# Sixteen blocks of rows in place of two phases in a sparse graph layer on eight cores

## The chip, the cores and the metric

The kernel runs on all 8 cores of one Trainium2 chip. The time is that of the slowest core, in microseconds of the device. Each core computes 1024 of the 8192 output rows; the cores exchange nothing. The engines are named as in the profile: PE is TensorE, DVE is VectorE, ACT is ScalarE, POOL is GpSimd, SP is SyncE.

## The reference

```python
def _L0_gnn_ref(x, adjacency, W, b):
    a_hat = adjacency + jnp.eye(adjacency.shape[0], dtype=adjacency.dtype)
    dinv = jnp.sum(a_hat, axis=1) ** (-0.5)
    a_norm = dinv[:, None] * a_hat * dinv[None, :]
    support = x @ W.T + b
    return a_norm @ support
x = _layernorm(x + _L0_gnn_ref(x, adj, W, b), axis=-1)
```

`x` is 8192 x 128 and `adj` 8192 x 8192, both float32. An entry of `adj` off the diagonal is nonzero with a chance of 0.000244141; the diagonal is nonzero. The 1024 output rows of a core need, of all other rows j, only those whose columns in the core's share hold a nonzero: such a row is called marked here. Of the 7168 other rows some 22% are marked (1 - exp(-1024 x 0.000244) = 0.22). Of a marked row j the core needs the whole row of `adj` (8192 values, 32 KB), for its sum and so for dinv[j], its row of `x`, and its 1024 entries in the core's share.

## The kernel before

**Phase 1** reads the core's share of all other rows transposed, `table[:, 0:1024]`, in 28 loads of 1 MB on SP's queue (`load`, L265), two tiles of 128 rows each. ACT takes the absolute sum of every row (L418), DVE turns it into marks (`mark`, L478 to L486) and adds the loads up into `own_sum` (`add`, L471 and L474), PE ranks the marked rows with two small bf16 matmuls a load (L657, L659), and POOL scatters the row numbers, 128 at a time, by their rank into `row_list` in memory (L333, 56 times). What is marked comes out as one dense list.

**Between the phases** the list is read back (L270 to L278 on SP), turned into row numbers for gathers (`places`, L493 and L495), the core's own block of `adj` is read and added up, the degrees of the own rows come from 8 matmuls with a column of ones (L689), POOL takes their root (L382), and DVE makes the base of the output (L557 to L567).

**Phase 2** takes the list in groups of 128 marked rows: 13 groups at 1599 rows, each nested in an `If` on the length of the list. POOL gathers a group's rows of `table` (L342) and, in H = 4 parts of 2048 columns, its rows of `adj` (L353) into a ring of three groups. DVE sums columns 0 to 959 of a part (`add_part`, L572), ACT the other 1088 (`add`, L432). PE turns the rows of `x` over (L706), ACT copies them (L439), PE multiplies them by W (L710), DVE adds the bias (L576). DVE then makes the degree, POOL its root (L396), DVE scales the support (L593), and PE adds the group into the output banks by 8 matmuls (`multiply`, L699). Before the groups, PE puts the base into the banks (L719) and adds the own block in 64 matmuls (L699 with `own_block`).

**The end** is the layer norm out of the output banks by DVE, ACT and POOL (L610 to L636) and four stores (L293). Ahead of the last multiplications PE runs three matmuls of 512 columns whose result nobody reads (WARM, L739).

A matmul of float32 operands stands in the trace as two records, so L739 x6 are three matmuls, and L699 x192 are 96.

Of the kernel before, what the change touches and what calls it, by code (L numbers as in the profile page):

```python
# [7 lines left out]
F32 = mybir.dt.float32  # L8
BF16 = mybir.dt.bfloat16
I32 = mybir.dt.int32  # L10
# [10 lines left out]

# [7 lines left out]
TILES = REST // P  # L42
B = 2
BATCHES = TILES // B
OWN_BATCHES = OT // B
CRING = 4
H = 4
HALF = N // H
GRING = 2
EARLY = 1 + GRING  # L50
EARLY_BATCHES = 8
EARLY_TAKEN = BATCHES - 4
TRING = 4
TABLE = OWN + F
ENTRY = 16
V_COLS = 960
PARTS = 2 * H + 1
SKIP = 16384
# [3 lines left out]
WARM = 3  # L62

def build_program():
    nc = bass.Bass("TRN2", target_bir_lowering=False)
    rest = nc.dram_tensor("rest", [REST * H, HALF], F32, kind="ExternalInput").ap()
    table = nc.dram_tensor("table", [REST + 1, TABLE], F32, kind="ExternalInput").ap()
# [5 lines left out]
    row_list = nc.dram_tensor("row_list", [REST, ENTRY], I32, kind="Internal").ap()  # L74
    list_rows = row_list.rearrange("(g q) e -> g (q e)", q=P)

    with ExitStack() as ctx:
# [6 lines left out]
        def bank(name, n=1):  # L84
            return ctx.enter_context(nc.psum_tensor(name, [P, n * BANK], F32))

        a_ring = sb("a_ring", [P, (1 + GRING) * H, HALF])
        c_ring = sb("c_ring", [P, CRING, B, OWN])
        own_block = sb("own_block", [P, OT, OWN])
        t_ring = sb("t_ring", [P, (1 + TRING) * TABLE])  # L90
        own_sum = sb("own_sum", [P, B, OWN])
        own_support = sb("own_support", [P, OT, F])
        base = sb("base", [P, OT, F])
        w_t = sb("w_t_sb", [P, F])
# [4 lines left out]
        zero = sb("zero", [P, 1], BF16)  # L99
        one = sb("one", [P, 1])  # L100
        neg_half = sb("neg_half", [P, OT])
        col_abs = sb("col_abs", [P, TILES])
        marks = sb("marks", [P, TILES], BF16)
        marked = sb("marked", [P, TILES + 1], BF16)
        skip = sb("skip", [P, TILES])
        rank_at = sb("rank_at", [P, TILES], U32)
        count = sb("count", [P, 1], I32)
        early_count = sb("early_count", [P, 1], I32)
        early_table_at = sb("early_table_at", [P, EARLY], U32)
        early_rest_at = sb("early_rest_at", [P, H, EARLY], U32)  # L110
        table_at = sb("table_at", [P, TILES], U32)
        rest_at = sb("rest_at", [P, H, TILES], U32)
        x_t = sb("x_t", [P, P])
        support = sb("support", [P, 2, F])
        last_support = sb("last_support", [P, F])
        parts = sb("parts", [P, TILES, PARTS])
        deg = sb("deg", [P, TILES])
        dinv = sb("dinv", [P, TILES])
# [8 lines left out]
        shift = sb("shift", [P, OT])  # L127

        list_buf = t_ring[0:TILES, EARLY * TABLE:EARLY * TABLE + P * ENTRY].bitcast(I32)
        own_x_t = c_ring[:, 0, 0]

        row_entry = own_support[:].rearrange("p r f -> p (r f)")[:, 0:TILES * ENTRY].bitcast(I32)\
            .rearrange("p (k e) -> p k e", e=ENTRY)
        early_f = x_t[0:EARLY]
        list_f = x_t[0:TILES]

        ps_out = bank("ps_out", PAIRS)
        ps_rank = [bank("ps_rank0"), bank("ps_rank1")]  # L140
        ps_turn = bank("ps_turn")
        ps_sup = bank("ps_sup")
        ps_own_deg, ps_count = ps_rank[0], ps_rank[1]
        ps_own_sup = [ps_sup, ps_rank[1]]

        def unused(k):

            return ps_out[:, (k % 2) * OWN:(k % 2 + 1) * OWN]
# [3 lines left out]
        c_in = [sem(f"c_in{k}") for k in range(CRING)]  # L152
        own_in = [sem(f"own_in{k}") for k in range(OWN_BATCHES)]
        a_in = [sem(f"a_in{k}") for k in range((1 + GRING) * H)]
        t_in = [sem(f"t_in{k}") for k in range(1 + TRING)]
        list_filled = sem("list_filled")
        list_cleared = sem("list_cleared")
        scattered = sem("scattered")
        list_in = sem("list_in")
        early_in = sem("early_in")  # L160
# [3 lines left out]
        own_turned = sem("own_turned")  # L164
        own_copied = sem("own_copied")
        found = sem("found")
        last_found = sem("last_found")
        mark_ready = sem("mark_ready")
        marked_ready = sem("marked_ready")
# [3 lines left out]
        counted = sem("counted")  # L173
        count_ready = sem("count_ready")
        early_counted = sem("early_counted")
        early_count_ready = sem("early_count_ready")
        early_float = sem("early_float")
        early_turned = sem("early_turned")
        early_at_ready = sem("early_at_ready")
        list_float = sem("list_float")  # L180
        list_turned = sem("list_turned")
        at_ready = sem("at_ready")
        own_sup_done = sem("own_sup_done")
        own_sup_ready = sem("own_sup_ready")
        own_added = sem("own_added")
        own_joined = sem("own_joined")
        own_summed = sem("own_summed")
        own_deg_ready = sem("own_deg_ready")
        own_dinv_ready = sem("own_dinv_ready")
        own_s_ready = sem("own_s_ready")  # L190
# [10 lines left out]
        last_v_summed = sem("last_v_summed")  # L201
        last_a_summed = sem("last_a_summed")
        last_deg_ready = sem("last_deg_ready")
        last_dinv_ready = sem("last_dinv_ready")
        last_s_ready = sem("last_s_ready")
        out_done = sem("out_done")
        own_scales = sem("own_scales")
        x_scaled = sem("x_scaled")
        base_ready = sem("base_ready")
        shift_ready = sem("shift_ready")  # L210
# [9 lines left out]
        def loaded(b):  # L220

            return c_in[b % CRING], (b // CRING + 1) * 16

        def a_place(g, h):
            return (0 if g == 0 else 1 + (g - 1) % GRING) * H + h

        def t_place(g):
            return 0 if g == 0 else 1 + (g - 1) % TRING

        def a_landed(g, h):
            return a_in[a_place(g, h)], (1 if g == 0 else (g - 1) // GRING + 1) * 16

        def a_part(g, h):
            return a_ring[:, a_place(g, h)]

        def t_landed(g):
            return t_in[t_place(g)], (1 if g == 0 else (g - 1) // TRING + 1) * 16

        def t_row(g):  # L240
            return t_ring[:, t_place(g) * TABLE:(t_place(g) + 1) * TABLE]
# [5 lines left out]
        def groups(eng, length, body, g=1):  # L247

            if g < TILES:
                with eng.If(length > g * P):  # L250
                    body(g)
                    groups(eng, length, body, g + 1)

        def list_length(eng):
            eng.wait_ge(count_ready, 1)
            return eng.value_load(count[0:1, 0:1])

        @block.sync
        def _(sp):
            def load(b):  # L260
                if b >= CRING:

                    sp.wait_ge(found, (b - CRING + 1) * B)
                    sp.wait_ge(own_added, b - CRING + 1)
                sp.dma_start(c_ring[:, b % CRING],  # L265
                             table[b * B * P:(b + 1) * B * P, 0:OWN].rearrange("(k p) i -> p k i", p=P))\
                  .then_inc(c_in[b % CRING], 16)

            def load_own(b):
                sp.dma_start(own_block[:, b * B:(b + 1) * B],  # L270
                             own_cols[b * B * P:(b + 1) * B * P].rearrange("(k p) i -> p k i", p=P))\
                  .then_inc(own_in[b], 16)

            for b in range(BATCHES):
                load(b)
                if b == CRING - 2:
                    sp.wait_ge(list_filled, 1)
                    sp.dma_start(list_rows, list_buf).then_inc(list_cleared, 16)  # L278
            for b in range(OWN_BATCHES):
                load_own(b)  # L280
            sp.dma_start(base[:], x_own.rearrange("(r p) f -> p r f", p=P)).then_inc(base_in, 16)
            sp.dma_start(w_t[:], w_t_in).then_inc(const_in, 16)
            sp.dma_start(bias[:], b_in.to_broadcast([P, F])).then_inc(const_in, 16)

            sp.wait_ge(early_float, 1)
            sp.wait_ge(scattered, TILES * 16)
            sp.dma_start(list_buf, list_rows).then_inc(list_in, 16)
            for q in range(PAIRS):
                if q < PAIRS - 1:
                    sp.wait_ge(normed_a, q + 1)  # L290
                else:
                    sp.wait_ge(normed_v, 1)
                sp.dma_start(out[q * 2 * P:(q + 1) * 2 * P].rearrange("(r p) f -> p r f", p=P),  # L293
                             base[:, 2 * q:2 * q + 2]).then_inc(stored, 16)
            sp.wait_ge(stored, PAIRS * 16)

        @block.gpsimd
        def _(pool):
            nc.gpsimd.memset(list_buf, REST).then_inc(list_filled, 1)
            nc.gpsimd.memset(ident[:], 0.0).then_inc(pre_set, 1)  # L300
            nc.gpsimd.memset(ones[:], 1.0).then_inc(pre_set, 1)
            nc.gpsimd.memset(marked[:, 0:1], 0.0).then_inc(const_set, 1)
            nc.gpsimd.memset(neg_half[:], -0.5).then_inc(const_set, 1)
            nc.gpsimd.memset(zero[:], 0.0).then_inc(const_set, 1)
# [33 lines left out]
            def gather_table(g, table_at):  # L338
                if g >= 1 + TRING:

                    pool.wait_ge(multiplied, g - TRING)
# [426 lines left out]
```

## Time and profile before

| | |
|---|---|
| median of 3 runs | 359.41 us (358.48 to 361.07) |
| span of the profiled execution, slowest core (core 7) | 358.1 us |
| spans of cores 0 to 7 | 357.2, 352.7, 341.5, 352.6, 355.0, 353.6, 354.6, 358.1 us |
| busy: PE, DVE, ACT, POOL | 27%, 49%, 44%, 52% of the span |
| moved by DMA | 96.15 MB, mean 268 GB/s |

The span runs from the first to the last instruction of one core; the runs' time is slightly above it. The busy shares are means over stages that differ: in phase 1 DVE, ACT and POOL all work beside the loads; in phase 2 the gathers run and the engines wait for them in turn. In the rows further down "us" is the start from the beginning of the span unless a busy time is meant.

### The profile page before, as it was taken

How to read it: one execution, taken by the hardware profiler on the slowest of the kernel's cores; microseconds unless marked ns; L12 is line 12 of the kernel's file. 1: busy time of each engine (PE TensorE's matmuls, PEld its weight loads, DVE VectorE, ACT ScalarE, POOL GpSimd, SP SyncE). 2: the span in 40 equal slices, each digit the busy share in tenths (PEclk: the TensorE clock that was granted, in tenths of full speed). 3: DMA queues.
4: the chain of work that ended last, by engine and by line, in shares of the span. 5: the costliest groups of instructions: out<-in, count | busy, mean ns of one | idle time of the engine just before them, and what ended most of it. 6: DMA issues, size and time to landing. Idle time of an engine off the chain costs nothing.

```text
span 358.1 us, 2865 instructions; the slowest of 8 cores (341.5 to 358.1 us)
## 1 busy us (share of the span) xinstructions
PE 97.6 (27%) x493; PEld 82.4 (23%) x493; DVE 175.4 (49%) x312; ACT 156.0 (44%) x255; POOL 187.0 (52%) x161
## 2 busy tenths in 40 slices
PE   0010110010110630015974325124043152351640
PEld 0000000000000630004964314224043042241420
DVE  0998879879789400127324343334343433434360
ACT  0899857657550100022424644254354442543620
POOL 9759896069888877781605534433434445200030
PEclk9999999999999999999995555565665555555685
DMA  6999999999999000599999999999999999996201
GB/s 156 322 279 306 319 297 323 326 320 321 311 312 292 10 2 2 151 303 327 323 335 332 337 332 337 338 319 342 327 336 339 329 334 338 309 331 259 105 14 46
DMA packets 22471, 96.15 MB, mean 268 GB/s; under 512 B 3773, under 2 KB 6077, under 8 KB 15933
## 3 DMA queue, kind: packets, MB, share of 16 engines
q0 software_dynamic: 11184, 60.22, 50.9%
q1 hardware_dynamic: 11260, 35.65, 31.9%
q14 instruction: 21, 0.17, 0.1%
q8 instruction: 6, 0.10, 0.1%
HBM read 96.89 MB, written 1.44 MB: 275 GB/s over the span
## 4 chain that ended last, share of the span: by engine, by line
DMA 59%; issue 15%; DVE 8%; PE 6%; ACT 6%; POOL 3%; SPq 1%; POOLq 1%; DVEq 0%; ACTq 0%
DMA a_ring<-rest,rest_at 37%; DMA c_ring<-table 16%; DMA own_block<-own_cols 6%; PE ps_out L699 5%; ACT ps_out L418 4%; DVE own_sum L474 3%; DVE parts L572 2%; POOL a_ring L353 2%; ACT a_ring L423 2%; PE ps_out L719 1%; SPq L270 1%; POOL own_dinv L382 0%; DVE base L567 0%; DVE own_sum L534 0%; DVE stats L610 0%
## 5 line engine op out<-in xcount | busy, mean ns | idle before, releaser
L333 POOL DMA_INDIRECT row_list<-own_support,rank_at x56 | 94.5, 1688 | 26.6 <-issue 13.5
L572 DVE TENSOR_REDUCE parts<-a_ring 128x1 f32<-128x960 f32 x52 | 59.4, 1151 | 73.0 <-DMA a_ring<-rest,rest_at 61.3
L353 POOL DMA_INDIRECT a_ring<-rest,rest_at x44 | 43.8, 995 | 85.1 <-ACT a_ring L432 71.4
L432 ACT ACTIVATE a_ring<-a_ring 128x1088 f32<-128x1088 f32 x52 | 57.6, 1108 | 32.0 <-DMA a_ring<-rest,rest_at 31.6
L699 PE MATMUL ps_out<-support,t_ring 128*128 128x128 f32 x192 | 43.0, 415 | 91.2 <-DVE support L593 91.2
L418 ACT ACTIVATE ps_out<-c_ring 128x1024 f32<-128x1024 f32 x55 | 55.9, 1016 | 24.5 <-DMA c_ring<-table 23.4
L474 DVE TENSOR_TENSOR own_sum<-own_sum,c_ring 128x2048 f32<-128x2048 f32 x27 | 61.9, 2293 | 9.3 <-DMA c_ring<-table 9.0
L699 PEld LDWEIGHTS ps_out<-support,t_ring 128*128 128x128 f32 x192 | 40.2, 318 | 93.7 <-issue 93.7
L432 ACT ACT_TABLE_LOAD x13 | 16.7, 1283 | 47.1 <-DMA a_ring<-rest,rest_at 35.1
L657 PE MATMUL ps_rank<-marks,before 128*128 128x2 bf16 x28 | 4.6, 163 | 92.7 <-DVE marks L478 92.7
L439 ACT COPY x_t<-ps_turn 128x128 f32<-128x128 f32 x13 | 3.5, 265 | 58.2 <-issue 33.0
L657 PEld LDWEIGHTS ps_rank<-marks,before 128*128 128x128 bf16 x28 | 2.9, 104 | 94.3 <-issue 94.3
L396 POOL TENSOR_TENSOR dinv<-deg,neg_half 128x1 f32<-128x1 f32 x12 | 6.9, 574 | 21.8 <-DVE deg L589 21.6
L593 DVE TENSOR_SCALAR support<-support,dinv 128x128 f32<-128x128 f32 x12 | 3.4, 286 | 25.6 <-POOL dinv L396 25.6
L699 PE MATMUL ps_out<-own_support,own_block 128*128 128x128 f32 x128 | 14.5, 276 | 0.0
L699 PEld LDWEIGHTS ps_out<-own_support,own_block 128*128 128x128 f32 x128 | 14.4, 192 | 0.1
L542 DVE TENSOR_TENSOR own_support<-ps_sup,bias 128x512 f32<-128x512 f32 x1 | 0.7, 691 | 24.6 <-DMA row_list<-own_support,rank_at 24.6
L471 DVE COPY own_sum<-c_ring 128x2048 f32<-128x2048 f32 x1 | 7.2, 7162 | 9.7 <-DMA c_ring<-table 9.7
L342 POOL DMA_INDIRECT t_ring<-table,table_at x10 | 10.4, 1036 | 1.8 <-issue 1.8
L423 ACT CAST a_ring<-zero 128x2048 f32<-128x2048 bf16 x6 | 11.3, 1880 | 0.0
L710 PE MATMUL ps_sup<-w_t_sb,x_t 128*128 128x128 f32 x26 | 8.4, 420 | 8.5 <-ACT x_t L439 7.3
L318 POOL MEMSET a_ring<- 128x2048 f32 x6 | 10.5, 1795 | 0.0
(87 smaller groups left out, 155.7 us busy)
## 6 DMA issues: line engine op xcount, KB each, us to landing
c_ring<-table SPq DMA_DIRECT2D x28, 1024.0 KB
own_block<-own_cols SPq DMA_DIRECT2D x4, 1024.0 KB, 20.0
row_list<-own_support,rank_at POOLq DMA_INDIRECT x56
a_ring<-rest,rest_at POOLq DMA_INDIRECT x44, 26.7
base<-x_own SPq DMA_DIRECT2D x1, 512.0 KB, 21.3
out<-base SPq DMA_DIRECT2D x4, 128.0 KB, 1.9
row_list<-t_ring SPq DMA_DIRECT2D x1, 448.0 KB
t_ring<-row_list SPq DMA_DIRECT2D x1, 448.0 KB
```

The source lines that it names most:

```text
L318: nc.gpsimd.memset(a_ring[:, k], 0.0).then_inc(ring_zeroed, 1)
L333: nc.gpsimd.indirect_dma_start(out=row_list, out_offset=bass.IndirectOffsetOnAxis(ap=rank_at[:, k:k + 1], axis=0), in_=row_entry[:, k], in ...
L342: nc.gpsimd.indirect_dma_start(out=t_row(g), out_offset=None, in_=table, in_offset=bass.IndirectOffsetOnAxis(ap=table_at[:, g:g + 1], axis=0),
L353: nc.gpsimd.indirect_dma_start(out=a_part(g, h), out_offset=None, in_=rest, in_offset=bass.IndirectOffsetOnAxis(ap=rest_at[:, h, g:g + 1], ...
L418: nc.scalar.activation(unused(k), c_ring[:, (k // B) % CRING, k % B], ACT.Abs, accum_out=col_abs[:, k:k + 1]).then_inc(found, 1)
L423: nc.scalar.copy(a_ring[:, k // B - 1], zero[:].to_broadcast([P, HALF])).then_inc(ring_zeroed, 1)
L432: nc.scalar.activation(share, share, ACT.Copy, accum_out=parts[:, g, H + h:H + h + 1]).then_inc(done, 1)
L474: nc.vector.tensor_tensor(own_sum[:], own_sum[:], tiles, ALU.add).then_inc(own_added, 1)
L572: nc.vector.tensor_reduce(parts[:, g, h:h + 1], a_part(g, h)[:, 0:V_COLS], AX_X, ALU.add).then_inc(done, 1)
L657: nc.tensor.matmul(ps_rank[b % 2][:, 0:B], before[:], marks[:, tiles], start=True, stop=False)
L699: done = nc.tensor.matmul(own_rows(r), columns[:, r * P:(r + 1) * P], s, start=False, stop=False)
L710: nc.tensor.matmul(ps_sup[:, 0:F], x_t[:], w_t[:], start=True, stop=True).then_inc(sup_done, 1)
```

## The change

The other rows are taken in W = 16 blocks of 448 rows (112 partitions, T = 4 rows on each). A block is loaded once, and its marked rows are ranked within the block. The 0/1 matrix that says which row has which rank (`onehot`, four of 112 x 127) is multiplied with the row numbers, which gives the block's list, and with the 448 x 1024 entries of the share, which gives the marked rows packed into at most CAP = 127 partitions; column 127 of the matrix is all ones, so that the same matmuls give the block's sum. There is no list in memory, no scatter and no gather of the share. The gather of `adj` rows, with `x` appended to part 0, goes by block (16 gathers of 4 parts, for up to 127 rows each; entries without a row are left out). Work of block w - 2 (sums, support, multiplication) stands in each engine's program behind that of block w. The own block is handled in block 8 and at the end. Where a block has more than 127 marked rows, the rest goes through a path of its own behind the loop (`over_list`, `over_group`), which a core enters only if its count of such rows is above zero.

The core of the diff (new lines; what they replace is shown above):

```diff
+KP = 112
+T = 4
+WROWS = KP * T
+W = REST // WROWS
+CAP = P - 1
+LAG = 2
+C_WINDOWS = 3
+A_RING = 9
+OVER_GROUPS = -(-W * (WROWS - CAP) // P)
...
+            def load(w):            # SP
+                if w >= C_WINDOWS:
+                    sp.wait_ge(compacted, w - C_WINDOWS + 1)
+                rows = own_t[w * WROWS:(w + 1) * WROWS].rearrange("(p t) i -> p t i", t=T)
+                for u in range(2):
...
+            def gather(w):          # POOL
+                pool.wait_ge(at_ready, w + 1)
+                for h in range(H):
+                    k = w * H + h - A_RING
+                    if k >= 0:
+                        pool.wait_ge(v_summed, k + 1)
+                        pool.wait_ge(a_summed, k + 1)
...
+            for w in range(W):
+                gather(w)
+                if w >= LAG:
+                    root(w - LAG)
...
+            def sum_rows(w):        # ACT
+                for h in range(H):
+                    act.wait_ge(*a_landed(w, h))
+                    share = a_cols(w, h)[:, V_COLS:]
+                    nc.scalar.activation(share, share, ACT.Copy, accum_out=parts[:, w, H + h:H + h + 1])\
+                      .then_inc(a_summed, 1)
+                    if h == 0:
+                        act.wait_ge(x_turned, w + 1)
...
+                        nc.scalar.copy(x_t[:], ps_sup[:, 0:P]).then_inc(x_copied, 1)
+            for w in range(W):
+                find(w)             # 4 absolute sums of 112 x 1024
...
+                if w >= LAG:
+                    sum_rows(w - LAG)
...
+            def pick(w):            # DVE
+                dve.wait_ge(found, (w + 1) * T)
+                nc.vector.tensor_scalar(marks[0:KP, cols], col_abs[0:KP, cols], 0.0, 1.0, ALU.not_equal, ALU.mult)
...
+                dve.wait_ge(ranked, w + 1)
+                nc.vector.tensor_tensor(rank[0:KP, cols], ps_rank[0:KP], skip[0:KP, cols], ALU.add)
...
+                for c in range(w * T, (w + 1) * T):
+                    nc.vector.tensor_scalar(onehot(c)[:, 0:CAP], slot_rank[0:KP, 0:CAP], rank[0:KP, c:c + 1], None,
+                                            ALU.is_equal).then_inc(onehot_ready, 1)
+                dve.wait_ge(indexed, w + 1)
...
+            def own_sums():
...
+                for k in range(2, OT):
+                    nc.vector.tensor_tensor(own_sum[:], own_sum[:], own_block[:, k], ALU.add).then_inc(own_added, 1)
+            for w in range(W):
+                pick(w)
+                if w == OWN_AT:
+                    own_supports()
+                    own_sums()
+                if w < LAG:
+                    keep(w)         # ct_ring <- ps_ct, 128 x 1024, after compacted w + 1
+                else:
+                    sum_part(w - LAG, 0)
+                    sum_part(w - LAG, 1)
+                    add_bias(w - LAG)
+                    keep(w)
+                    sum_part(w - LAG, 2)
+                    sum_part(w - LAG, 3)
+                    scale(w - LAG)
...
+            def over_list():
+                nc.vector.memset(over_all, 0.0).then_inc(over_zeroed, 1)   # 128 x 9728
...
+                for c in range(TILES):                                     # 64
+                    if c >= 2:
+                        dve.wait_ge(over_listed, c - 1)
+                    nc.vector.tensor_scalar(onehot(c), slot_rank[0:KP], over_lo[0:KP, c:c + 1], None, ALU.is_equal)
+                    nc.vector.tensor_scalar(over_rows[0:KP, c % 2], group_no[0:KP], over_hi[0:KP, c:c + 1],
+                                            row_no[0:KP, c:c + 1], ALU.is_equal, ALU.mult).then_inc(over_hot, 1)
...
+            def pick(w):            # PE
+                pe.wait_ge(mark_ready, w + 1)
+                nc.tensor.matmul(ps_rank, before[0:KP], marks[0:KP, cols], start=True, stop=False)
+                for t in range(1, T):
+                    done = nc.tensor.matmul(ps_rank[:, t:T], ones[0:KP], marks[0:KP, w * T:(w + 1) * T - t],
+                                            start=False, stop=t == T - 1)
+                for t in range(T):
+                    c = w * T + t
+                    pe.wait_ge(onehot_ready, c + 1)
+                    done = nc.tensor.matmul(ps_at[0:CAP], onehot(c)[:, 0:CAP], row_no[0:KP, c:c + 1],
+                                            start=t == 0, stop=t == T - 1)
...
+                for n in range(2):
+                    half = slice(n * BANK, (n + 1) * BANK)
+                    for t in range(T):
+                        done = nc.tensor.matmul(ps_ct[:, half], onehot(w * T + t), c_tile(w, t)[:, half],
+                                                start=t == 0, stop=t == T - 1)
+                done.then_inc(compacted, 1)
+            for w in range(W):
+                pick(w)
+                if w == OWN_AT:
+                    own_supports()
+                if w >= LAG:
+                    g = w - LAG
+                    make_support(g)
+                    pe.wait_ge(s_ready, g + 1)
+                    pe.wait_ge(ct_copied, g + 1)
+                    multiply(ct(g), support[0:CAP, g % 2], range(OT), first=g == 0).then_inc(multiplied, 1)
...
+            pe.wait_ge(sup_ready, W - LAG)
+            groups(pe, list_length(pe), over_group)
+            make_support(W - LAG)
+            pe.wait_ge(base_ready, 1)
 ...                                  # base, 64 matmuls of the own block, then blocks 14 and 15
```

## Rows read from the trace of the kernel before

**Rows 1.** Page, head: the span.

```profile
span 358.1 us, 2865 instructions; the slowest of 8 cores (341.5 to 358.1 us)
```

**Rows 2.** Stretches: length; busy (instructions) of PE, PEld, DVE, ACT, POOL; clock; DMA; GB/s.

```profile
117.00:145.00 28.00, 8.79 (x40) 8.36 (x40) 3.65 (x3) 1.17 (x2) 22.34 (x22) 1.00 0.04 4
241.00:270.00 29.00, 8.44 (x38) 7.67 (x38) 10.58 (x15) 12.69 (x21) 11.21 (x13) 0.62 0.99 333
```

**Rows 3.** POOL's DMA queue on core 7, core 0 and core 1: packets, MB, share.

```profile
q0 software_dynamic: 11184, 60.22, 50.9%
...
q0 software_dynamic: 11184, 60.16, 50.8%
...
q0 software_dynamic: 11184, 60.85, 51.8%
```

**Rows 4.** Groups of instructions by line and shape: busy us, mean ns, idle before.

```profile
L739 PE MATMUL ps_turn<-own_block,ident 128*128 128x512 f32 x6 | 4.5, 915 | 3.2 <-issue 3.2
L699 PE MATMUL ps_out<-own_support,own_block 128*128 128x128 f32 x128 | 14.5, 276 | 0.0
L657 PE MATMUL ps_rank<-marks,before 128*128 128x2 bf16 x28 | 4.6, 163 | 92.7 <-DVE marks L478 92.7
L593 DVE TENSOR_SCALAR support<-support,dinv 128x128 f32<-128x128 f32 x12 | 3.4, 286 | 25.6 <-POOL dinv L396 25.6
L572 DVE TENSOR_REDUCE parts<-a_ring 128x1 f32<-128x960 f32 x52 | 59.4, 1151 | 73.0 <-DMA a_ring<-rest,rest_at 61.3
L534 DVE TENSOR_TENSOR own_sum<-own_sum 128x1024 f32<-128x1024 f32 x1 | 1.2, 1226 | 0.1
L432 ACT ACTIVATE a_ring<-a_ring 128x1088 f32<-128x1088 f32 x52 | 57.6, 1108 | 32.0 <-DMA a_ring<-rest,rest_at 31.6
L418 ACT ACTIVATE ps_out<-c_ring 128x1024 f32<-128x1024 f32 x55 | 55.9, 1016 | 24.5 <-DMA c_ring<-table 23.4
L353 POOL DMA_INDIRECT a_ring<-rest,rest_at x44 | 43.8, 995 | 85.1 <-ACT a_ring L432 71.4
```

**Rows 5.** Timeline, 240 to 272 us: start, us, engine, line.

```profile
245.79 3.73 PE L699 MATMUL ps_out<-support,t_ring 128*128 128x128 f32 x16 [9.66 <-DVE support L593]
...
249.12 0.23 PEld L706 LDWEIGHTS ps_turn<-ident,t_ring 128*128 128x128 f32 x1
...
250.29 0.46 PE L710 MATMUL ps_sup<-w_t_sb,x_t 128*128 128x128 f32 x2 [0.66 <-ACT x_t L439]
```

**Rows 6.** Timeline, 330 to 358 us: the last group's degree and multiplication.

```profile
341.90 0.16 DVE L601 TENSOR_REDUCE deg<-parts 128x1 f32<-128x9 f32 x1 [0.17 <-DVE parts L572]
...
343.36 0.68 PE L699 MATMUL ps_out<-last_support,t_ring 128*128 128x128 f32 x4 [1.59 <-DVE last_support L604]
```

**Rows 7.** PE by stretches of 1 us: length, busy (instructions), granted clock, DMA, GB/s.

```profile
221.00:222.00 1.00, 0.34 (x2) 0.50 1.05 319
...
249.00:250.00 1.00, 0.63 (x4) 0.82 0.98 336
...
253.00:254.00 1.00, 0.00 (x0) 0.50 0.93 280
```

**Rows 8.** Timeline, 0 to 30 us: the first load is in, DVE's first copy, POOL's zeroing.

```profile
5.22 10.52 POOL L318 MEMSET a_ring<- 128x2048 f32 x6
...
9.67 7.16 DVE L471 COPY own_sum<-c_ring 128x2048 f32<-128x2048 f32 x1 [9.67 <-DMA c_ring<-table]
...
13.61 1.03 ACT L418 ACTIVATE ps_out<-c_ring 128x1024 f32<-128x1024 f32 x1 [0.48 <-DMA c_ring<-table]
```

**Rows 9.** PE's timeline, 117 to 170 us: own rows turned, own degrees.

```profile
118.61 1.08 PE L675 MATMUL ps_turn<-ident,base 128*128 128x128 f32 x4 [11.17 <-DMA base<-x_own]
...
124.81 3.41 PE L689 MATMUL ps_rank<-one,own_sum 128*128 128x1 f32 x16
```

**Rows 10.** The chain that ended last, in order of time: start, us, what.

```profile
158.16 1.69 POOL own_dinv L382
...
164.12 3.60 PE ps_out L719 x8
```

More of the change, by code:

```diff
@@ L127, in build_program @@
         shift = sb("shift", [P, OT])
[L131 to L137, printed above, removed]
+        in_window = sb("in_window", [P, W])
+        over = sb("over", [P, W])
+        over_sum = sb("over_sum", [P, 1])
@@ L255, in list_length @@
             eng.wait_ge(count_ready, 1)
-            return eng.value_load(count[0:1, 0:1])
+            return eng.value_load(over_count[0:1, 0:1])
         @block.sync
         def _(sp):
[L260 to L267, printed above, removed]
@@ L288, in _ @@
+            for w in range(W - C_WINDOWS, W):
+                keep_sums(w)
             for q in range(PAIRS):
@@ L403, in _ @@
+            groups(pool, list_length(pool), over_group)
+            for w in range(W - LAG, W):
+                root(w)
             for q in range(PAIRS):
@@ L607, in bank_stats @@
+            groups(dve, list_length(dve), over_group)
+            for w in range(W - LAG, W):
+                sum_part(w, 0)
+                sum_part(w, 1)
+                add_bias(w)
+                sum_part(w, 2)
+                sum_part(w, 3)
+                scale(w)
             def bank_stats(q):
@@ new lines, in multiply, with own_supports @@
+            def multiply(columns, s, tiles, first=False, last=False):
+                for r in tiles:
+                    done = nc.tensor.matmul(own_rows(r), columns[:, r * P:(r + 1) * P], s,
+                                            start=first and r % 2 == 0, stop=last and r % 2 == 1)
+                return done
+            def own_supports():
+                pe.wait_ge(base_in, 16)
+                pe.wait_ge(const_in, 32)
+                pe.wait_ge(sup_ready, OWN_AT - LAG)
+                for n in range(2):
+                    if n == 1:
+                        pe.wait_ge(own_copied, 1)
+                    for r in range(OT // 2):
+                        done = nc.tensor.transpose(ps_sup[:, r * P:(r + 1) * P], base[:, n * OT // 2 + r], ident[:])
+                    done.then_inc(own_turned, 1)
+                for n in range(2):
+                    pe.wait_ge(own_copied, 2)
+                    if n == 1:
+                        pe.wait_ge(own_sup_ready, 1)
+                    for r in range(OT // 2):
+                        at = (n * OT // 2 + r) * P
+                        done = nc.tensor.matmul(ps_sup[:, r * F:(r + 1) * F], own_x_t[:, at:at + P], w_t[:],
+                                                start=True, stop=True)
+                    done.then_inc(own_sup_done, 1)
+                pe.wait_ge(own_sup_ready, 2)
@@ L764 @@
             "b": b,
-        })
+        } | {f"rest{h}": np.ascontiguousarray(others[:, h * PCOLS:(h + 1) * PCOLS]) for h in range(1, H)})
     res = run_bass_kernel_spmd(build_program(), in_maps, core_ids=list(range(CORES)))
```

733 lines of the change are left out of this document (332 added, 401 removed).

## The prediction

> **What bounds the kernel now.** I read the page's head first: the span that the sum is made against [rows 1]. The runs' median, 359.4, lies 1.3 us above it. Then the stretches: between the phases, from 117 to 145 us, the DMA engines move 4 GB/s while POOL is still scattering; from 241 to 270 they move 333 GB/s at a share of 0.99 [rows 2]. So the transfers bound phase 2, and the 28 us without transfers are the gap that blocks would close. Then I read what one step on each engine lasts [rows 4], because the blocks' steps wait for each other.
>
> **The data first.** From the reference's inputs I counted the marked rows: 1597, 1618, 1531, 1636, 1578, 1599, 1587 and 1599 on cores 0 to 7. POOL's queue bears the count out: core 1 moves 0.63 MB more than core 7, 19 rows by 32.8 KB are 0.62, and core 0 moves 0.06 MB less, 2 rows [rows 3]. By blocks of 448 the counts lie between 77 and 128. One of the 128 blocks, block 11 of core 0, has 128 marked rows, one above CAP. So core 0, and it alone, enters the overflow path, for one row, and the time is that of the slowest core.
>
> **One steady block.** I follow the waits from the end of block w's packing (eight matmuls of 512 columns) to the end of the next. PE turns over and multiplies `x` of block w - 2 only now: 249.12 to 250.75, 1.6 us [rows 5]. DVE, in order: bias 0.3 (as L593), `keep` of 128x1024 between 0.55 and 3.6 (half of the free part, 1.1 us, and half of the whole of the 2048-column copy [rows 8]), taken as 1.2 by the nearest row of its shape (L534), two part sums of 1.15 (L572) [rows 4]: 5.4. Degree, root, scale and the hand to PE: 341.90 to 343.36, 1.5 [rows 6]: 6.9. PE may pick block w + 1 only behind the multiplication of w - 2: 3.7 [rows 5]: 10.6. Four rank matmuls of 0.16 (L657) [rows 4]: 11.3. Rank and first one-hot on DVE, 0.16 and 0.29 with their hands, 0.65: 11.9. The other one-hots run beside the four matmuls of one column, 0.43 each (3.41 by 8) [rows 9]: 13.6. ACT stands beside this: three sums of 1.11 and four absolute sums of 1.02 [rows 4] behind its copy are done at about 8.8, ahead of PE, so they cost nothing; with a faster PE they would be late next.
>
> Packing: 128 columns took 0.227 us at the high clock (14.5 by 64) [rows 4], so 512 take 0.91 and eight 7.3. At the low clock 256 columns took 0.90 [rows 10], so eight take 14.4. Three such matmuls took 4.5 [rows 4], two low and one high: begun low the packing is 2 x 1.8 + 6 x 0.91 = 9.1. The multiplication's burst ahead of it raised the clock in one case and not in another: 0.82 at 249, 0.50 at 221 [rows 7]. I take the mean of 7.3 and 9.1, 8.2. A block costs 13.6 + 8.2 = 21.8 us.
>
> The transfers of a block are 448 x 4 KB + 100 x 33.3 KB = 5.2 MB, at 333 GB/s 15.5 us [rows 2]: hidden with 6 us to spare. POOL's four gather issues (1.0 each, L353) [rows 4] wait for sums of w - 2 but are two blocks ahead of their use. SP's keep of the sums (4 KB) and its loads wait for packings long past.
>
> **Removed.** 56 scatters, the list's trip through memory, 28 x 2.3 us of own sums on DVE, 6.5 MB of gathers from `table`, the gap of 28 us. In a sum by waits they are worth what they no longer hold up: the time is built anew below.
>
> **Head.** DVE's and POOL's zeroing of the ring lie beside the first loads. The first copy on DVE took 7.16 us and ended 1.1 us behind POOL's zeroing (16.83 against 15.74), so it seems to have stood still beside it [rows 8]. The Trainium skill (SBUF — State Buffer, Who interferes with whom) says that DVE in a two-port mode and GpSimd exclude each other for a whole instruction; by that rule DVE's five zeroings would stand behind POOL's four and the first pick at about 17.7, 1.2 us later than I take it, and the trace's copy agrees. The second load is in at 13.6 [rows 8], two more absolute sums make 15.7; I take 16.5 for the first find. Pick 3.4 (0.5 + 0.65 + 0.65 + 1.7), packing 9.1: 29. Blocks 1 and 2 wait for keep (1.2), pick (3.4), packing (8.2): 54.6.
>
> **Sum.** Thirteen blocks, 3 to 15: 283.4, to 338.0. Block 8 has the own rows: on PE 118.61 to 124.81, 6.2 [rows 9], one more copy and two bias adds that nothing hides, 0.3 to 1.2 each by L593 and L534, taken 0.65, with hands 8.6; then seven sums of 1.23 on DVE (L534) [rows 4], 8.9; then the two part sums that lay beside the packing, with the rest 7.6. That is 25.1 where 6.9 stood: +18.2, to 356.2.
>
> Behind the last packing: 10.6 as above; 16 matmuls of one column 6.8; own root to base matmul, 158.16 to 164.12, 6.0 and 0.3 [rows 10]; base 3.6 [rows 10], own block 14.5 [rows 4]: 398. Block 14 at the high clock 1.8; support, bias, two sums, scale of block 15: 1.6 + 0.3 + 2.3 + 1.5: 405.5. From the last scale's hand to the end 358.1 - 343.36 = 14.7 [rows 1, 6]: **420** for a core without overflow.
>
> **Core 0** adds, between its base and the last two blocks: zeroing 9728 columns, from 5 (1.1 for 2048, the free part of the copy in [rows 8]) to 11.7 (rate of L572), taken 8; some twenty small operations of 0.16, 3.5; 64 rounds of a one-hot (0.29), a second operation (0.16) and a matmul (0.43) with two in flight. A round costs 0.45 if DVE bounds it, 1.1 if all stands in a line; I take 0.55, as only every second hand is waited for: 35 (29 to 70). Then five gathers of 1.0 and their landing, 7.5; four sums of 2048 columns at L572's rate, 9.8; support to multiplication, 0.3 + 1.5 + 3.7. That is 69, and one support 1.6 behind it: 71. 420 + 71 + 1.3 = **492 us**.
>
> **Rivals.**
> - *PE keeps the high clock.* Multiplication 1.8, the one-column matmuls 0.27 (half of 0.43 is the floor, as loads lie in it): ACT's find at 8.8 and PE at 9 meet, 11.3 + 7.3 = 18.6 a block, 13 x 3.2 less: 450. For it: the clock did rise behind a burst [rows 7]. Against it: idle stretches remain in every block, and at 253 it is 0.50 again, behind a last matmul that ended at 250.75 [rows 5, 7]. 12%.
> - *PE stays at the low clock.* Both bursts of multiplications shown ran at 3.7 us, the low clock, and one left it there [rows 5, 7]; were it low all through the packing, a block would take 13.6 + 14.4 = 28, 13 x 6.2 more: 573. The Trainium skill (TensorE: Matmul & The Clock Gate, Why this matters for your kernels) says that idle gaps between bursts of matmuls take the clock back to low; by that rule this is the outcome if the waits in a block count as such gaps for the packing too. Against it: the three long matmuls took 4.5 us together, where three at the low clock take 5.4 [rows 4, 10]. 10%.
> - *Overflow cheap or not entered:* if the path costs under 20 us, 421 to 440. Only a count that the inputs don't have, or steps that overlap where the code waits, would do it. 6%.
> - *Transfers set the pace, with overflow:* if the sums of w - 2 and the pick of w + 1 overlapped after all, a block took 15.5, and the own work of block 8 hid: 492 - 82 - 18 = 392. 3%.
> - *Faster.* The same without the overflow: 321. The mechanism is that the loop runs at the transfers' 15.5 us; it decides from 17 us a block (359 - 1.3 - 54.6 - 18 - 64 by 13), and only on cores without overflow. With it 11.6 would be needed, under what the transfers allow. For it: the gap is real. Against it: PE's wait for the scaled support ahead of the next pick is in the code. 4%; that it comes within 1% of no change, 1%.
> - *Forecast:* 64%.
>
> **How the numbers follow.** A block may be off by 2 us either way by the packing's clock and by `keep`: 26 us; the overflow's rounds go 6 down or 35 up. Range 448 to 545: it takes in the first rival's time and leaves out the low clock, the cheap overflow and the cases below. 1% is about what a measurement of this kernel tells from no change. Slower by over 1%: 0.95; within: 0.01; faster: 0.04.
>
> **What would show it.** In the profile after: the packing's eight matmuls in 7 to 9 us, one block in about 22 us from one packing's end to the next, DMA share near 0.7 in the loop and not 0.99; PE waiting for DVE's scale and DVE for PE's packing in turn; core 0 some 70 us above the others, with 64 small matmuls in a row behind block 15. Wrong it would be if the cores lay together, or if the loop showed the DMA share of phase 2.

## The result and the profile after

The changed kernel takes 519.31 us (517.58 to 522.44, 4 runs) where the kernel before took 360.24 in the same comparison: a ratio of 1.443, 95% interval 1.436 to 1.451. The forecast was 492 with a range of 448 to 545. In some executions the cores of one die show a lower clock and take some per cent longer; both runs of e2 and both of e10 below were of that kind, so their times are upper bounds, and e10 is compared by its cores 4 to 7, the less disturbed die.

The page of the profile and the cores' spans come first. The span stood at 358.1 us before [rows 1].

```profile
span 517.0 us, 4259 instructions; the slowest of 8 cores (433.9 to 517.0 us)
PE 320.6 (62%) x1098; PEld 215.4 (42%) x1098; DVE 200.6 (39%) x467; ACT 146.2 (28%) x281; POOL 93.1 (18%) x111
...
PE 58%; DVE 15%; issue 14%; POOL 5%; DMA 3%; ACT 2%; DVEq 1%; POOLq 0%; ACTq 0%; SPq 0%
```

```profile
core 0: 517.0 us, clock 0.666
core 1: 446.8 us, clock 0.688
...
die 0 (median of its cores): 447.7 us, clock 0.694
die 1 (median of its cores): 439.8 us, clock 0.699
```

Core 0 stands 69 us above its die, and the chain is 58% PE and 3% DMA. Next the timeline of one block on core 0, from the end of one packing (340.23 + 10.10) to the end of the next; columns are start, duration, engine and line.

```profile
340.23 10.10 PE L650 MATMUL ps_ct<-c_ring,s_ring 112*128 112x512 f32 x16
...
350.99 0.46 PE L662 MATMUL ps_sup<-w_t_sb,x_t 128*128 128x128 f32 x2 [0.56 <-ACT x_t L400]
...
351.63 0.29 DVE L460 TENSOR_TENSOR support<-ps_sup,bias 128x128 f32<-128x128 f32 x1 [8.84 <-PE ps_sup L662]
...
351.87 1.22 DVE L449 COPY ct_ring<-ps_ct 128x1024 f32<-128x1024 f32 x1
...
353.01 2.20 DVE L453 TENSOR_REDUCE parts<-a_ring 128x1 f32<-128x960 f32 x2
...
355.38 0.16 DVE L465 TENSOR_REDUCE deg<-parts 128x1 f32<-128x9 f32 x1 [0.17 <-DVE parts L453]
...
357.30 3.75 PE L666 MATMUL ps_out<-support,ct_ring 127*128 127x128 f32 x16 [5.85 <-DVE support L468]
...
358.39 0.17 DVE L427 TENSOR_SCALAR marks<-col_abs 112x4 bf16<-112x4 f32 x1 [1.34 <-ACT junk L387]
...
361.31 0.16 DVE L433 TENSOR_TENSOR rank<-ps_idx,skip 112x4 f32<-112x4 f32 x1 [2.68 <-PE ps_idx L636]
...
362.08 1.83 PE L642 MATMUL ps_idx<-row_no,s_ring 112*127 112x1 f32 x8 [0.95 <-DVE s_ring L438]
...
363.77 10.27 PE L650 MATMUL ps_ct<-c_ring,s_ring 112*128 112x512 f32 x16
```

Read down the brackets: DVE waited 8.84 us for the packing and the support behind it, PE waited 5.85 us for DVE's scale, and the next pick waited for the multiplication. The engines take turns. From 350.33 to 363.77, 13.4 us pass before PE packs again; the block, from the end of one packing (350.33) to that of the next (374.04), takes 23.7.

The clock in stretches of 1 us (length, PE busy, granted clock, DMA, GB/s), and two long stretches of the loop on either side of block 8:

```profile
345.00:346.00 1.00, 1.00 (x2) 0.50 0.96 383
346.00:347.00 1.00, 1.00 (x3) 0.88 0.22 79
...
353.00:354.00 1.00, 0.00 (x0) 0.54 0.65 131
```

```profile
54.00:193.00 139.00, 95.04 (x284) 58.06 (x283) 43.57 (x94) 51.67 (x100) 27.59 (x30) 0.67 1.02 249
235.00:374.00 139.00, 95.21 (x282) 58.22 (x282) 45.76 (x96) 52.58 (x102) 27.59 (x30) 0.66 0.63 202
```

The multiplication at 357.3 ran at the low clock (3.75 us), and the packing that began at 340.2 stayed there until 346. It fell again once PE only waited. The stretches hold six blocks each, 3 to 8 and 10 to 15; the DMA share is 1.02 in the first and 0.63 in the second, yet on this core blocks take 23.2 us on the mean in both: here the chain of waits sets the pace, with the transfers just keeping up in the first half.

Last, core 0's overflow path in the timeline:

```profile
401.08 8.16 DVE L532 MEMSET c_ring<- 128x9728 f32 x1 [2.04 <-issue]
...
437.46 1.11 PE L720 MATMUL ps_idx<-over_rows,s_ring 112*128 112x41 f32 x4 [0.27 <-DVE over_rows L558]
...
438.84 1.11 PE L720 MATMUL ps_idx<-over_rows,s_ring 112*128 112x41 f32 x4 [0.27 <-DVE over_rows L558]
...
456.62 0.20 DVE L561 TENSOR_SCALAR over_at<-ps_idx 128x41 uint32<-128x41 f32 x1 [0.88 <-PE ps_idx L720]
...
465.57 8.87 DVE L569 TENSOR_REDUCE over_parts<-c_ring 128x1 f32<-128x2048 f32 x4 [8.75 <-DMA c_ring<-rest,over_at]
...
480.93 0.30 PE L658 MATMUL ps_sup<-ident,a_ring 128*128 128x128 f32 x1 [1.05 <-issue]
```

Two rounds of the list take 1.38 us (437.46 to 438.84), 64 of them 44. From the base (ready at 399.04) to the support of block 14 (480.93) core 0 spends 81.9 us for one row.

### The profile page after: what moved, and what is told of

Same layout as the page of the kernel before. It is cut to its first block, busy times and chain, and to the rows that moved or that the text cites. A ratio compares the mean times of both kernels' runs of the same rounds, so it can differ in the third digit from the quotient of the medians.

```text
span 517.0 us, 4259 instructions; the slowest of 8 cores (433.9 to 517.0 us)
## 1 busy us (share of the span) xinstructions
PE 320.6 (62%) x1098; PEld 215.4 (42%) x1098; DVE 200.6 (39%) x467; ACT 146.2 (28%) x281; POOL 93.1 (18%) x111
## 3 DMA queue, kind: packets, MB, share of 16 engines
q1 hardware_dynamic: 8112, 34.80, 26.9%
## 4 chain that ended last, share of the span: by engine, by line
PE 58%; DVE 15%; issue 14%; POOL 5%; DMA 3%; ACT 2%; DVEq 1%; POOLq 0%; ACTq 0%; SPq 0%
PE ps_ct L650 30%; PE ps_out L666 14%; PE ps_idx L642 5%; PE ps_idx L720 4%; DVE parts L453 3%; DMA c_ring<-own_t 2%; DVE s_ring L556 2%; POOL dinv L344 2%; POOL a_ring L337 2%; DVE c_ring L532 2%; DVE over_rows L558 1%; DVE over_parts L569 1%; DVE own_sum L485 1%; PE ps_sup L662 1%; ACT a_ring L394 1%
## 5 line engine op out<-in xcount | busy, mean ns | idle before, releaser
L650 PE MATMUL ps_ct<-c_ring,s_ring 112*128 112x512 f32 x256 | 156.9, 782 | 0.0
L337 POOL DMA_INDIRECT a_ring<-rest,row_at x64 | 64.3, 1005 | 297.2 <-DVE row_at L441 134.3
L666 PE MATMUL ps_out<-support,ct_ring 127*128 127x128 f32 x256 | 55.7, 406 | 92.1 <-DVE support L468 92.1
L650 PEld LDWEIGHTS ps_ct<-c_ring,s_ring 112*128 112x128 f32 x256 | 64.2, 258 | 80.5 <-issue 80.5
L666 PEld LDWEIGHTS ps_out<-support,ct_ring 127*128 127x128 f32 x256 | 52.0, 310 | 95.3 <-issue 95.3
L387 ACT ACTIVATE junk<-c_ring 112x1024 bf16<-112x1024 f32 x64 | 66.6, 1043 | 7.2 <-DMA c_ring<-own_t 7.2
L720 PE MATMUL ps_idx<-over_rows,s_ring 112*128 112x41 f32 x128 | 34.5, 411 | 29.1 <-DVE over_rows L558 29.1
L720 PEld LDWEIGHTS ps_idx<-over_rows,s_ring 112*128 112x128 f32 x128 | 30.7, 310 | 32.8 <-issue 32.8
L642 PE MATMUL ps_idx<-row_no,s_ring 112*127 112x1 f32 x128 | 27.7, 338 | 15.0 <-DVE s_ring L438 15.0
L642 PEld LDWEIGHTS ps_idx<-row_no,s_ring 112*127 112x127 f32 x128 | 26.8, 313 | 15.9 <-issue 15.9
L449 DVE COPY ct_ring<-ps_ct 128x1024 f32<-128x1024 f32 x16 | 19.6, 1223 | 17.9 <-PE ps_ct L650 17.9
## 6 DMA issues: line engine op xcount, KB each, us to landing
a_ring<-rest,row_at POOLq DMA_INDIRECT x64, 13.6
```

The lines of the kernel that those rows point to most:

```text
L337: nc.gpsimd.indirect_dma_start(out=a_part(w, h), out_offset=None, in_=rest[h], in_offset=bass.IndirectOffsetOnAxis(ap=row_at[:, w:w + 1], ...
L387: nc.scalar.activation(junk[0:KP, k % 2], c_tile(w, t), ACT.Abs, accum_out=col_abs[0:KP, k:k + 1]).then_inc(found, 1)
L449: nc.vector.tensor_copy(ct_ring[:, w % CT_RING], ps_ct[:]).then_inc(ct_copied, 1)
L642: done = nc.tensor.matmul(ps_at[0:CAP], onehot(c)[:, 0:CAP], row_no[0:KP, c:c + 1], start=t == 0, stop=t == T - 1)
L650: done = nc.tensor.matmul(ps_ct[:, half], onehot(w * T + t), c_tile(w, t)[:, half], start=t == 0, stop=t == T - 1)
L666: done = nc.tensor.matmul(own_rows(r), columns[:, r * P:(r + 1) * P], s, start=first and r % 2 == 0, stop=last and r % 2 == 1)
```

## The experiments

Theory: the waits within a block, in line, set the time, and core 0's overflow path lies on top. Rivals: the transfers set the pace; the clock or core 0's place is the cause. Each time below is of one run (of e2, e8, e9 and e10 there are two, of which the faster is given); the kernel before stood at 357.7 to 361.5 beside them, so differences of a few us between experiments say little.

**e1: other rows in a block.**

```diff
-                rows = own_t[w * WROWS:(w + 1) * WROWS].rearrange("(p t) i -> p t i", t=T)
+                rows = own_t[0:REST].rearrange("(p b t) i -> b p t i", b=W, t=T)[w]
...
-            nc.gpsimd.iota(row_no[:], pattern=[[WROWS, W], [1, T]], base=-NONE, channel_multiplier=T,
+            nc.gpsimd.iota(row_no[:], pattern=[[T, W], [1, T]], base=-NONE, channel_multiplier=W * T,
```

> The same work with other rows in a block: block w holds rows (16 p + w) 4 to +3 of partition p, so that no block of any core has more than 125 marked rows and no core enters the overflow path. If the path is what lifts core 0, all cores lie between 434 and 452 us and the time is about 448 (71 to 82 us less than the changed kernel). If core 0 is slow for another reason (its place on the chip, its transfers), it stays near 517.

Measured: 449.75 us, cores 435.1 to 448.0, core 0 at 436.1 where it was at 517.0. The path was what lifted core 0, by 81 us, and it cost the kernel 70, as core 5 now ends last. The rest, 90 us above the kernel before, is in all cores.

**e2: PE kept busy while it waits.**

```diff
                     make_support(g)
+                    pe.wait_ge(at_ready, w + 1)
+                    at = (w * T) % S_RING
+                    for k in range(6):
+                        nc.tensor.matmul(ps_idx[:], ident[0:KP], s_ring[0:KP, at:at + T], start=True, stop=True)
                     pe.wait_ge(s_ready, g + 1)
```

> Six matmuls of 512 columns whose result nobody reads, from the one-hots of the block, stand in PE's program between the support of block w - 2 and the wait for its scale, to keep the granted clock up in the 5.9 us in which PE idled. Theory of the chain: multiplication 3.75 to 1.9 us, packing 9.8 to 6.9, a block 23.3 to about 18.6, core 0 about 455 us. Rival, transfers bind the first half (DMA share 1.02 between 54 and 193 us): blocks 3 to 8 stay at 23 and only the second half gains, about 490. If the clock has no part in it: 517.

Measured: 477.3 us. In PE's timeline of core 0 behind block 9:

```profile
262.23 5.32 PE L702 MATMUL ps_idx<-s_ring,ident 112*128 112x512 f32 x12
268.24 2.02 PE L666 MATMUL ps_out<-support,ct_ring 127*128 127x128 f32 x16 [0.70 <-DVE support L468]
...
272.17 7.11 PE L650 MATMUL ps_ct<-c_ring,s_ring 112*128 112x512 f32 x16
```

More work on PE made the kernel 42 us faster (33 by the other run, 486.0). The multiplication fell from 3.75 to 2.02 and the packing from 9.9 to 7.1 or 8.8, so a block took 18.0 or 19.7. Blocks 3 to 5 took 19.7, 17.9 and 19.7 as well, against the rival; but blocks 6 to 8 took 20.5, 27.3 and 24.3. Each theory holds in a part of the loop, and the time lies between the 455 of one and the 490 of the other.

**e3 and e12: DVE's share beside the packing** (the same kernel on two chips).

```diff
                 pick(w)
-                if w == OWN_AT:
-                    own_supports()
                 if w >= LAG:
-                    g = w - LAG
-                    make_support(g)
+                    make_support(w - LAG)
+                pack(w)
+                if w == OWN_AT:
+                    own_supports()
+                if w >= LAG:
+                    g = w - LAG
...
+                    sum_part(w - LAG, 2)
+                    sum_part(w - LAG, 3)
+                    scale(w - LAG)
+                if w == OWN_AT:
+                    own_supports()
+                    own_sums()
+                keep(w)
```

> Support of block w - 2 ahead of the packing of block w on PE, and all four sums, bias and scale ahead of keep on DVE, so that DVE's share lies beside the packing. Theory of the chain: packing 9.8 + multiplication 1.9 to 3.7 + pick 3.1 + support 1.6, a block 16.5 to 18 us, core 0 about 440. Rival, transfers are close behind: all 128 entries of a gather are read whether marked or not (HBM read is 102.37 MB on seven cores with 1531 to 1636 marked rows), 6.1 MB a block at about 320 GB/s are 19 us, core 0 about 465. If the order costs nothing: 517.

> The kernel of e3 once more, as the base on this chip for the next: 459 with core 0's overflow, the other cores near 382, DMA share 1.02 at about 255 GB/s from 54 to 193 us.

Measured: 459.5 and 468.9, the other seven cores between 366 and 385 in both. Two packings on core 1 of e12:

```profile
251.43 8.73 PE L650 MATMUL ps_ct<-c_ring,s_ring 112*128 112x512 f32 x16
...
265.18 8.73 PE L650 MATMUL ps_ct<-c_ring,s_ring 112*128 112x512 f32 x16
```

In blocks 10 to 13 a block now takes 13.75 us, 9.5 less than the 23.2 of the changed kernel and less than either theory gave: packing 8.7, multiplication 1.8, pick 2.1, support 1.1. Some 4 of the 9.5 are the clock, which the shorter waits keep up (packing 8.7 for 9.9, multiplication 1.8 for 3.7, the one-column matmuls 1.0 for 1.8); the rest is DVE's share beside the packing. In blocks 4 to 8 it takes 23.5 to 26.3, and 23.2 in block 14. Once the chain is short, the first half belongs to the transfers (DMA share 1.01 on core 1), as the rival had it; only half of what the order gives comes through.

**e4 and e8: e1 and e3 together** (again on two chips).

> Both e1 (other rows in a block, no overflow) and e3 (DVE's share beside the packing). If the two effects are independent, e3's time less 71 to 82 us: 365 to 390. By the chain alone 365, with the transfers at 19 us a block 390.

> The kernel of e4 once more, as the base on this chip for the next two: 394 within 1.5%. Its slowest core again ends near 392, with blocks 4 to 8 at 20 to 28 us each and the blocks behind 9 mostly at 13.7.

Measured: 394.2 and 391.0. Overflow and order add up, but this is still 9% above the kernel before. The next runs take the transfers apart. The page of every core says what is special in them; here cores 1 and 2 of the changed kernel, with 1618 and 1531 marked rows:

```profile
q0 software_dynamic: 9216, 53.86, 40.2%
q1 hardware_dynamic: 8112, 34.80, 31.3%
HBM read 102.37 MB, written 0.52 MB: 230 GB/s over the span
...
q0 software_dynamic: 9216, 50.96, 39.9%
q1 hardware_dynamic: 8112, 34.80, 31.0%
HBM read 102.37 MB, written 0.52 MB: 230 GB/s over the span
```

The bytes moved follow the marked rows (87 rows, 2.9 MB), the figure of HBM read does not: 2048 entries of 33.3 KB and the loads make 102.4. Either an entry that is left out is read all the same, or the figure counts what was asked for.

**e5: all 128 entries moved** (the list also starts out filled with the last row).

```diff
-                nc.vector.tensor_scalar(row_at[0:CAP, w:w + 1], ps_at[0:CAP], float(NONE), None, ALU.add)\
+                nc.vector.tensor_scalar(row_at[0:CAP, w:w + 1], ps_at[0:CAP], float(NONE), float(REST - 1), ALU.add, ALU.min)\
```

> The kernel of e4, with entries without a marked row pointing at the last row in place of being left out, so that all 128 entries of a gather are moved (some 15 MB more on a core; their products are zero). If an entry that is left out costs its transfer all the same, as HBM read of 102.37 MB on all cores says, the time stays at 394 within 2%. If leaving out saves the transfer, 15 MB at 0.25 to 0.3 MB per us add 50 to 60 us to the transfers: 435 to 450.

Measured: 415.9, 22 to 25 above e4 and e8, between the two forecasts. Core 1 of e8 and then of e5, in their pages:

```profile
DMA packets 17353, 88.95 MB, mean 229 GB/s; under 512 B 3944, under 2 KB 6248, under 8 KB 7272
q0 software_dynamic: 9216, 53.86, 48.2%
...
DMA packets 17353, 103.25 MB, mean 250 GB/s; under 512 B 2224, under 2 KB 4528, under 8 KB 5552
q0 software_dynamic: 9216, 68.16, 56.2%
```

HBM read is again 102.37 MB, whether entries are moved or not, so it can't show a read. The packets can: e5 has 1720 fewer under 512 bytes, 4 for each of 430 entries. A left-out entry stands in the trace as a packet of 4 bytes, and in e8 those last 12 ns on the mean, the 8 KB ones 448. POOL's queue took 187.6 us of all engines (48.2% of 389.2) and now takes 232.2 (56.2% of 413.1). That is 44.6 us for 14.3 MB, 3.1 per MB, nearly the 3.4 to 3.5 that moved bytes take. So a left-out entry costs at most a tenth of a moved one, and the theory that it costs its transfer all the same, on which e3's and e7's forecasts also lean, is refuted. The kernel lost only 25 of the 44.6 us because the DMA engines had idle time to give: both queues together were busy for 83% of the span in e8 and 89% in e5, which leaves 65 and 47 us.

**e7, e9, e10: fewer entries and their order.**

```diff
-                        out=a_part(w, h), out_offset=None, in_=rest[h],
-                        in_offset=bass.IndirectOffsetOnAxis(ap=row_at[:, w:w + 1], axis=0),
+                        out=a_part(w, h)[0:112], out_offset=None, in_=rest[h],
+                        in_offset=bass.IndirectOffsetOnAxis(ap=row_at[0:112, w:w + 1], axis=0),
```

e7 also has `pattern=[[1, P]]` for the ranks of the slots, e9 has that alone, and e10 has the cut with ranks spread by 16.

> The kernel of e4 with 112 entries a gather in place of 128 (ranks in the order of partitions; rows of rank 112 and above are not gathered, at most 15 a block, so a part of the sums is left out). 8.5 MB less are read, of which nearly all had no row. If reads of left-out entries hold up the transfers and these the blocks: 20 to 30 us less than e4, about 368. If transfers do not bind or left-out entries cost nothing: 394.

> The kernel of e4 with ranks in the order of partitions (slot p holds rank p) in place of the order spread over groups of partitions; 128 entries as in e4, same bytes. If the spread is what keeps the 16 DMA engines evenly loaded, and e7 was slow for want of it, this comes out at 415 to 430 with a lower rate of transfers (near 235 GB/s where e4 has 254 to 284). If e7 was slow because of the 112 partitions, this stays at 394.

> 112 entries a gather as in e7 (the gathers of rank 112 and above are left out), but the ranks spread so that each group of 7 partitions holds ranks 16 apart. If the order was e7's trouble, and reads of left-out entries cost time, 8.5 MB less at the 1.4 us per MB that the moved 14.3 MB of e5 cost give 383, at 0.29 MB per us 365. If left-out reads cost nothing: 394. If 112 partitions are the trouble: near 425 again.

Measured: 424.9, 404.7 and at most 423.2. Asking for 256 entries less made e7 31 to 34 us slower than e4 and e8, against both of its forecasts. e9 puts 10 to 14 us on the order, less than it forecast. On cores 4 to 7 the median span is 387 us in e8, 398 in e9, 404 in e10 and 412 in e7: at either order 112 entries cost some 14 to 17 us more than 128 (across two chips, on which the kernel before differs by 4). POOL's queue on core 1 of e8, e7 and e10, each in its page:

```profile
q0 software_dynamic: 9216, 53.86, 48.2%
```

```profile
q0 software_dynamic: 8192, 53.59, 51.9%
```

```profile
q0 software_dynamic: 8192, 53.59, 53.5%
```

48.2% of 389.2 us by 53.86 MB are 3.48 us of all engines per MB; 51.9% of 418.1 us by 53.59 are 4.05, and 53.5% of 418.2 us 4.17. e9, in e7's order with 128 entries, has 3.37. The changed kernel puts its blocks' loads onto 112 partitions too (KP), at 31.3% of 446.8 us by 34.8 MB, 4.0, where SP's queue before took 31.9% of 358.1 by 35.65, 3.2. That led to e11.

**e6: a shorter packing, on e1.** The second half of the columns is packed by one matmul in place of four.

```diff
-                    for t in range(T):
+                    last = T - 1 if n == 0 else 0
+                    for t in range(last + 1):
```

> The kernel of e1 with five matmuls of packing in place of eight: the second 512 columns are packed from one of the four rows of a partition only, the rest is left out. Chain alone: 2.6 us less in every block (three matmuls of 0.86 at the high clock), about 450 - 16 x 2.6 = 408 us. With blocks 4 to 8 held by the transfers at 24 us, only the others gain: about 422. If packing lay beside other work: 450.

Measured: 431.9, 17.8 below e1 and short of both forecasts of a gain, 408 and 422. Behind block 9 each block takes 20.48 on core 5, where e1 took 23.55, 23.7, 23.8 and 21.1 in turn: 2.6 less on the mean, as the chain has it. Blocks 5 to 8 took 23.4 to 27.0 and gained little, and blocks 3 and 4 took 27.4 and 35.0 where e1 took 23.1 and 24.7, which gave back what the head had won. The packing is on the path wherever the transfers are not.

**e11: the loads onto 128 partitions, on e3.**

```diff
+                np_ = P if w < W - 1 else KP
-                rows = own_t[w * WROWS:(w + 1) * WROWS].rearrange("(p t) i -> p t i", t=T)
+                rows = own_t[w * WROWS:w * WROWS + np_ * T].rearrange("(p t) i -> p t i", t=T)
...
-                    sp.dma_start(c_ring[0:KP, at:at + 2], rows[:, 2 * u:2 * u + 2])\
+                    sp.dma_start(c_ring[0:np_, at:at + 2], rows[:, 2 * u:2 * u + 2])\
```

> The kernel of e3 with the blocks' loads onto 128 partitions in place of 112 (partitions 112 to 127 get rows of the next block that nothing uses; 4.2 MB more in all; the last block's load stays at 112). Theory: a transfer onto 112 partitions moves at a lower rate, as e7 and e10 showed for gathers; SP's queue takes 4.0 us of all engines per MB where it took 3.2 with 128. Then the loads cost 39 x 3.2 = 125 us of transfers in place of 34.8 x 4.0 = 139, and blocks 4 to 8 gain together some 5 to 15 us; cores 1 to 7 come to about 370. If only bytes count: 4.2 MB more at 4.0 us each are 17 us, about 395.

Measured: 430.7 against 468.9; without core 0, 346 to 352 against 372 to 385. The stretch of blocks 3 to 8 on core 1 of e12 and then of e11:

```profile
54.00:193.00 139.00, 84.14 (x286) 49.67 (x287) 45.98 (x98) 48.76 (x95) 25.99 (x29) 0.72 1.01 259
```

```profile
54.00:193.00 139.00, 92.27 (x337) 55.09 (x335) 57.67 (x110) 55.05 (x104) 29.15 (x32) 0.78 0.93 318
```

3.9 MB more are loaded, and the rate goes from 259 to 318 GB/s, back to what the kernel before had (333 in phase 2 [rows 2]); blocks 5 to 8 take 17.5 to 20.6 in place of 23.5 to 26.0. The gain is 31 us on the median of cores 1 to 7, about three times what I gave, because the gathers beside the loads speed up as well: POOL's queue goes from 48.0% of 380.4 us to 46.5% of 350.3 for the same 53.86 MB, 3.4 to 3.0 us per MB. The Trainium skill (SBUF — State Buffer, The DMA setup-cost knee) gives the rule to use 128 partitions where transfers bind.
## Why the prediction held, step by step

| step | forecast, us | core 0, us |
|---|---|---|
| to the end of block 2's packing | 54.6 | 54.3 |
| 13 blocks | 283.4 | 302.0 |
| block 8's own rows | 18.2 | 17.7 |
| last packing to the base | 23.7 | 25.0 |
| overflow | 71 | 81.9 |
| base to the last scale's hand | 25.6 | 24.5 |
| end | 14.7 | 11.6 |
| sum | 491 | 517.0 |

- **The head** came out to 0.3 us by two misses that cancel. The first packing began at 17.6 us in place of 20, as DVE's zeroings did not stand behind POOL's; each of the next two blocks took 13.7 in place of 12.8.

```profile
2.94 7.46 POOL L323 MEMSET a_ring<- 128x2176 f32 x4
3.86 1.87 DVE L422 MEMSET a_ring<- 128x2176 f32 x1 [0.40 <-issue]
...
10.68 1.87 DVE L422 MEMSET a_ring<- 128x2176 f32 x1 [0.40 <-issue]
```

- **The block's waits.** The fixed part was given as 13.6 and took 13.4; the hands in the timeline above lie within 0.5 us of the forecast's (the rank matmuls took 0.3 in place of 0.65, the hand behind them 0.3 more). e3 shows that it is the order that costs, with the clock that goes with its waits, and not the work.
- **The packing was mis-sized.** I took 8.2 as the mean of "raised by the burst ahead" (7.3) and "begun low" (9.1). It took 9.8 to 10.4 in three of four blocks and 8.8 in the fourth, 9.9 on the mean of the 13. Why every fourth is shorter stays open. The multiplication's burst did not raise the clock for it, and the packing itself ran low for some 6 us (340.2 to 346), not 3.6. That is 1.7 us by 13 blocks, 22; the rest of a block took 0.3 less than forecast, so the blocks hold 18.6 of the 26 us that are missing, and the overflow path 11.
- **The overflow path** was seen from the count of the inputs, and e1 confirms its price: 70 us of the kernel's time. Its rounds were mis-sized: 0.69 us, not 0.55. DVE's two operations (0.29 and 0.30, the second priced at 0.16), PE's 0.55 and the hand between them don't overlap as I had it. The zeroing (8.2 against 8) and the gathers and sums held.
- **The transfers were the step that failed**, though it cost the forecast nothing. I gave 5.2 MB a block in 15.5 us, hidden with 6 us to spare, and a DMA share near 0.7, and named the share of phase 2 (0.99) as the sign of being wrong. The first half had 1.02. Two terms were wrong. The rate of 333 GB/s [rows 2] is one of 128 partitions, while the loads went onto 112: the first half moved 249, and e11 gives most of it back. And the own block's four loads, 4.2 MB, issued between 48 and 105 us, stood in no term: 249 GB/s by 139 us are 5.8 MB for each of six blocks. That it did not show on core 0 is luck, as the chain was just as long; on core 1 blocks 4 and 8 took 30.6 and 26.9. In e3 it does.
- **The rivals.** The high clock throughout, forecast as 450, needs PE to be kept busy; e2 did so and came to 477, as transfers took the rest. The low clock throughout, forecast as 573, did not come either: the packing began low, but the clock rose within it. The overflow was neither cheap nor avoided. The faster rival fell twice: the chain does not overlap, and 15.5 us a block were not to be had in the first half.

**Where the expected gain went.** The gap of 28 us between the phases is closed: the changed kernel's transfers never stop before the loop's second half. It was given back three times over, by a chain of 23 us a block, by 112 partitions, and by one row too many on core 0. Of the 159 us, 70 are the overflow (e1) and some 56 come back by the order, with the clock's part in it (e1 to e4). The remaining 33 are about what e11 takes off its seven cores by the loads, 31; that both are the same 30 us is not shown. e11's seven cores at 346 to 352 lie under the slowest core before; a kernel with that load and no overflow was not run.

## What to carry to other kernels

Before merging phases into a pipeline, write down what each engine's program does between two bursts of the busiest engine: a lag of two blocks in the data hides nothing if one block's program waits for the other engine in the middle. Look at the data's extremes, not the mean: one block of 128 in 128 blocks decided 70 us, since the slowest core is the time. And choose the number of partitions of a transfer before that of the arithmetic.

## What the runs showed of the hardware

- An entry that a gather leaves out costs the DMA engines at most a tenth of a moved one: it is a packet of 4 bytes that takes some 12 ns, a moved one of 8 KB takes 448 (e8, e5). The page's HBM read, 102.37 MB, is the same in both and doesn't tell them apart.
- Queues of transfers onto 112 partitions took 3.8 to 4.3 us of all engines per MB, onto 128 some 3.0 to 3.6; beside loads onto 112 the gathers onto 128 are slowed as well, 3.4 for 3.0 (e7, e9, e10, e11; what in the chip does it was not tried).
- Six matmuls a block whose result nobody reads made a kernel some 42 us faster by the clock they kept (e2).
- A zeroing of 9728 float32 columns on DVE took 8.16 us; a float32 matmul of one column takes 0.46 us at the low clock and 0.25 at the high one, the packing's of 512 columns 1.7 and 0.86.
